# Bank assignment, ternary chunk size, load order and engine shares in an eight-core decoder layer

**Trace summary.** How to read it: one execution, slowest core, us unless ns; L and a number is a source line. 1 busy time by engine, 2 the same in 40 slices (tenths; PEclk the granted TensorE clock), 3 DMA queues, 4 the chain that set the end, 5 groups by cost and what they waited for, 6 DMA issues and landing times.

```text
span 126.7 us, 3303 instructions; the slowest of 8 cores (123.4 to 126.7 us)
## 1 busy us (share of the span) xinstructions
PE 107.6 (85%) x1309; PEld 63.7 (50%) x1309; DVE 92.9 (73%) x197; ACT 68.9 (54%) x128; POOL 31.2 (25%) x51
## 2 busy tenths in 40 slices
PE   5999999999999768999999899989785856579950
PEld 1366664455755433465554456545442413269940
DVE  5763853978988917497798967989999997544541
ACT  4026257786788819478775645875956641015500
POOL 5300110001110420200539103510859020104611
PEclk9999999999999985699999999999999999999997
DMA  3741665018559581734200003150004000000001
GB/s 44 197 129 52 158 151 83 4 19 156 106 142 171 81 151 30 166 99 105 91 4 0 6 0 65 23 92 1 0 5 85 3 3 0 0 5 0 0 0 41
DMA packets 6383, 7.81 MB, mean 62 GB/s; under 512 B 640, under 2 KB 4704, under 8 KB 6368
## 3 DMA queue, kind: packets, MB, share of 16 engines
q0 software_dynamic: 1760, 3.15, 16.4%
q1 hardware_dynamic: 4176, 4.06, 11.1%
q10 hardware_dynamic: 432, 0.39, 1.3%
HBM read 7.41 MB, written 0.13 MB: 60 GB/s over the span
## 4 chain that ended last, share of the span: by engine, by line
PE 58%; DVE 24%; issue 6%; ACT 4%; DMA 4%; POOL 1%; POOLq 0%; SPq 0%; ACTq 0%; DVEq 0%
PE psum L955 11%; PE psum L938 6%; PE psum L959 6%; PE psum L1024 5%; PE psum L1119 4%; PE psum L909 4%; DMA kq<-negT 4%; PE psum L1008 3%; PE psum L1079 3%; PE psum L1017 3%; PE psum L1065 2%; DVE neg_max L731 2%; DVE neg_max L728 2%; PE psum L1031 2%; ACT probs L598 2%
## 5 line engine op out<-in xcount | busy, mean ns | idle before, releaser
L598 ACT ACTIVATE probs<-psum 128x1024 f32<-128x1024 f32 x24 | 24.6, 1024 | 18.3 <-PE psum L970 13.1
L728 DVE TENSOR_REDUCE neg_max<-psum 128x4 f32<-128x1024 f32 x16 | 19.3, 1219 | 8.7 <-PE psum L955 8.7
L970 PE MATMUL psum<-kq 32*128 32x256 f32 x128 | 17.2, 424 | 0.0
L955 PE MATMUL psum<-kq 32*128 32x256 f32 x128 | 17.2, 424 | 0.0
L1065 PE MATMUL psum<-probs,v_aug 128*32 128x256 f32 (+1 forms) x256 | 13.2, 331 | 2.7 <-DVE y_sb L741 2.7
L938 PE MATMUL psum<-mask_b,ident_b 64*64 64x256 bf16 (+2 forms) x96 | 9.9, 282 | 4.0 <-DMA kq<-negT 1.9
L731 DVE TENSOR_REDUCE neg_max<-psum 128x8 f32<-128x1024 f32 x8 | 9.7, 1222 | 4.4 <-PE psum L959 4.3
L909 PE MATMUL psum<-group_b 128*128 128x512 bf16 x37 | 10.6, 441 | 1.6 <-DVE group_b L698 1.5
L955 PEld LDWEIGHTS psum<-kq 32*128 32x128 f32 x128 | 10.2, 194 | 3.4 <-issue 2.9
L471 POOL DMA_DIRECT2D w_sb<-in_w_ffn x6 | 3.2, 538 | 34.3 <-DMA w_sb<-in_w_ffn 14.8
L1065 PEld LDWEIGHTS psum<-probs,v_aug 128*32 128x32 f32 x256 | 6.8, 109 | 8.9 <-DVE y_sb L741 3.3
(11 more groups left out here) (148 smaller groups left out, 214.9 us busy)
## 6 DMA issues: line engine op xcount, KB each, us to landing
w_sb<-in_w_ffn POOLq DMA_DIRECT2D x6, 256.0 KB, 4.0
w_sb<-w_delta POOLq DMA_DIRECT2D x6, 256.0 KB, 3.6
xT<-in_xT SPq DMA_DIRECT2D x4, 256.0 KB, 4.2
x_sb<-in_x SPq DMA_DIRECT2D x4, 256.0 KB, 3.7
ctx_sb<-in_ctx SPq DMA_DIRECT2D x4, 256.0 KB, 2.9
w_third<-in_w_third SPq DMA_DIRECT2D x1, 320.0 KB, 3.3
wqT<-in_w_query SPq DMA_DIRECT2D x2, 128.0 KB, 4.6
kq<-negT SPq DMA_DIRECT2D x16, 2.0 KB
```

Source lines behind the costliest of these rows:

```text
L598: nc.scalar.activation(dst, src, ACT.Exp, scale=SCALE).then_inc(exp_done, 1)
L728: nc.vector.tensor_reduce(to, src.rearrange("p (j v t) -> p j v t", j=2, v=2), AX_X, ALU.max, negate=True).then_inc(max_done, 1)
L955: ins = nc.tensor.matmul(bank(k + j)[:, T * v:T * (v + 1)], q_sb[rows, v, b, m, P:T], k_sb[rows, v, b, m], start=False, stop=True, skip_gr ...
L970: ins = nc.tensor.matmul(bank(k + j)[:, T * v:T * (v + 1)], k_sb[rows, v, b, m, 0:P], q_sb[rows, v, b, m], start=False, stop=True, skip_gr ...
```

**Timings so far.**

| what | value |
|---|---|
| median of 3 runs | 128.67 us (127.82 to 134.31) |
| profiled execution, its own time | 128.52 us |
| its span on the slowest core | 126.7 us (all cores 123.4 to 126.7) |
| TensorE (PE) busy | 107.6 us, 85% |
| VectorE (DVE) busy | 92.9 us, 73% |
| ScalarE (ACT) busy | 68.9 us, 54% |
| GpSimd (POOL) busy | 31.2 us, 25% |
| mean DMA rate | 62 GB/s, 7.81 MB in all |

**Computes.**

```python
# x: (4, 256, 256); 16 heads of 16; 64 latents; hidden width 1024
k_eff = (Wq_w.T @ Wuk_w).reshape(nh, hs, nl)
v_eff = (Wuv_w.T @ Wo_w.T).reshape(nl, nh, hs).transpose(1, 0, 2)
c_kv = x @ Wdkv_w.T
q = heads_of(x @ Wq_w.T)
attn = softmax(causal(einsum(q, k_eff, c_kv) / sqrt(hs)))
y = attn @ c_kv @ v_eff
x1 = layernorm(x + y)
# every core needs max|x1| over all rows and max|ctx| over all of ctx, as one scale each
x2 = layernorm(x1 + dequant(fp8(x1)) @ dequant(fp8(ctx)) + bias)
# ternary weights: groups of 64, scale = mean|w|, q = clip(round(w / scale), -1, 1)
gate, up = split(x2 @ ternary(w_gate_up).T)
h = silu(gate) * up
out = layernorm(x2 + (h * rsqrt(mean(h * h) + eps)) @ ternary(w_proj).T)
```

**Change tried.**

- A score wave may take any pair of banks that starts at an even bank; `q`, `k` and `V` of later batches take one bank each and are copied out by one instruction where two were used.
- `ckv`, `keT` and `veff` are made for 64 partitions once, and not for both halves of 128.
- `PV`, `yT`, `YT` and `norm` go by two groups of heads for each batch, with twice the columns; `YT` has a bank of its own.
- Ternary chunks have 2048 columns (three of them), with one buffer for each intermediate and not two.
- The context is loaded before the first shifted wave; the last two pieces of xT and the rows of x come after the first shift.
- The selection of the core's own rows (`own`) moves from GpSimd to ScalarE and VectorE, and the rounding of the context (`cq`) from GpSimd to VectorE.
- The squares of the first six hidden units are summed on VectorE before TensorE sums them over partitions.

```diff
-WCH = 1024
+WCH = 2048
 NW = WALL // WCH
 WBANK = 512
+W_SUMS = WCH // WBANK
...
-keT:0@6 ckv:0@7 q:0:0@0 keT:1@7 k:0:0@2 k:0:1 q:0:1 SS:0:1@4,2 q:1:0@0 q:1:1 ckv:1@6 SS:2:3@4,2 ckv:2@7 veff@6 wS:0:0@7
-k:1:0@0 M:0@6 SS:4:5@4,2 k:1:1 wS:0:1@7 ckv:3@6 V:0@4 M:1@7 W:6:0@0,2 wS:1:0@6 q:2:0@4 W:7:1@2,0 q:2:1 wS:1:1@7 W:8:2@0,2
-q:3:0@4 q:3:1 wS:2:0@6 W:9:3@2,0 k:2:0@4 wS:2:1@7 k:2:1 W:10:4@0,2 M:2@6 PV:0@7 W:11:5@4,0 YT:0 PV:1@6 W:12:6@2,0 YT:1 M:3@7
-wS:3:0@6 wS:3:1@7 W:13:7@4,0 wS:4:0@6 V:1@2 wS:4:1@7 W:14:8@4,0 PV:2@6 PV:3@7 W:15:9@2,0 k:3:0@4 YT:2 k:3:1 YT:3 W:16:10@0,2
-M:4@6 PV:4@7 wS:5:0@6 W:17:11@4,0 PV:5@6 YT:4 W:18:12@2,0 M:5@7 V:2@4 YT:5 wS:5:1@7 W:19:13@0,2 PV:6@6 W:20:14@4,2 YT:6
-PV:7@7 W:21:15@0,2 ctxmax@6 YT:7 V:3@4 W:22:16@2,0 PV:8@7 M:6@6 W:23:17@4,0 PV:9@6 YT:8 YT:9 M:7@7 TT:18:19@2,4 PV:10@7
-PV:11@6 YT:10 TT:20:21@0,2 YT:11 xoT@7 PV:12@6 TT:22:23@4,0 PV:13@7 YT:12 YT:13 PV:14@6 PV:15@7 YT:14 YT:15
+keT:0@5 ckv:0@3 q:0:0@6 keT:1@5 k:0:0@2 k:0:1 q:0:1 SS:0:1@4,0 ckv:1@6 SS:2:3@2,4 SS:4:5@0,6 k:1:0@3 k:1:1 veff@5 wS:0:0@4
+M:0@2 wS:0:1@1 wS:0:2@3 wS:0:3@0 q:1:0@2 M:1@6 q:1:1 V:0@6 V:1@7 W:6:0@2,4 W:7:1@6,0 W:8:2@2,4 W:9:3@0,6 W:10:4@2,4
+W:11:5@6,0 ckv:2@4 PV:0@5 PV:1@1 wS:1:0@2 M:2@6 YT:0@5 wS:1:1@7 q:2:0@3 wS:1:2@6 YT:1@1 wS:1:3@0 q:2:1 k:2:0@5 k:2:1 q:3:0@4
+M:3@6 q:3:1 W:12:6@6,2 W:13:7@4,0 W:14:8@2,6 W:15:9@4,0 W:16:10@6,2 PV:2@0 ckv:3@1 W:17:11@4,6 k:3:0@0 k:3:1 wS:2:0@2 M:4@3
+PV:3@7 YT:2@3 wS:2:1@6 ctxmax@4 wS:2:2@5 M:5@0 YT:3@2 xoT@3 wS:2:3@6 V:2@7 W:18:12@4,0 W:19:13@2,6 W:20:14@4,0 W:21:15@6,2
+W:22:16@4,0 PV:4@3 M:6@2 W:23:17@6,0 V:3@3 M:7@0 TT:18:19@6,4 PV:5@2 TT:20:21@6,0 YT:4@4 YT:5@5 TT:22:23@6,2 PV:6@0 YT:6@1
+PV:7@6 YT:7@1
...
-ckv:0 keT:0 keT:1 k:0:0 q:0 q:1 ckv:1 wA:0 ckv:2 veff wS:0:0 neg:0 k:1:0 k:1:1 wS:0:1 wA:1 ckv:3 neg:1 V:0 exp:0 wS:1:0 exp:1
-q:2 wS:1:1 wA:2 exp:2 wS:2:0 q:3 exp:3 wS:2:1 k:2:0 k:2:1 neg:2 yT:0 exp:4 exp:5 wA:3 yT:1 exp:6 neg:3 wA:4 wS:3:0 wS:3:1
-exp:7 wS:4:0 V:1 wS:4:1 exp:8 yT:2 yT:3 wA:5 exp:9 k:3:0 k:3:1 neg:4 exp:10 wS:5:0 yT:4 exp:11 yT:5 exp:12 neg:5 V:2 wS:5:1
-exp:13 yT:6 exp:14 yT:7 exp:15 dist:0 V:3 exp:16 yT:8 neg:6 cq yT:9 exp:17 neg:7 exp:18 yT:10 dist:1 exp:19 yT:11 exp:20 xoT
-exp:21 yT:12 exp:22 yT:13 exp:23 yT:14 yT:15 dist:2 whole
+keT:0 ckv:0 keT:1 k:0 q:0 ckv:1 wA:0 k:1 neg:0 veff wS:0:0 wS:0:1 neg:1 wS:0:2 q:1 wS:0:3 V:0 V:1 exp:0 exp:1 exp:2 exp:3
+exp:4 exp:5 wA:1 yT:0 ckv:2 yT:1 neg:2 wS:1:0 wS:1:1 wS:1:2 wS:1:3 q:2 k:2 neg:3 q:3 exp:6 exp:7 own exp:8 exp:9 wA:2 yT:2
+ckv:3 exp:10 exp:11 k:3 neg:4 wS:2:0 yT:3 wS:2:1 neg:5 wS:2:2 wS:2:3 xoT V:2 exp:12 exp:13 dist:0 exp:14 exp:15 exp:16 yT:4
+neg:6 exp:17 V:3 neg:7 cq exp:18 exp:19 yT:5 exp:20 exp:21 dist:1 exp:22 yT:6 exp:23 whole dist:2 yT:7
...
-q:0 k:0:1 max:0 max:1 q:1 max:2 max:3 max:4 max:5 wB:0 wT:0 max:6 wO:0 q:2 max:7 wU:0 wC:0 wB:1 max:8 wT:1 wO:1 q:3 max:9
-wU:1 wB:2 max:10 wT:2 wO:2 wU:2 max:11 norm:0 wC:1 norm:1 max:12 wC:2 max:13 wB:3 wO:3 wT:3 max:14 wU:3 wB:4 max:15 norm:2
-norm:3 wT:4 max:16 wO:4 sta:0 max:17 norm:4 cmax:0 max:18 norm:5 cmax:1 wU:4 cmax:2 cmax:3 max:19 cspread max:20 norm:6 wC:3
-max:21 norm:7 ctxmax wB:5 wC:4 max:22 max:23 norm:8 own sta:1 norm:9 far:0 cq1 wT:5 nrm:0 norm:10 wO:5 norm:11 wU:5 wC:5
-far:1 sta:2 norm:12 norm:13 cq2 gs:13 norm:14 norm:15 gs:15 sta:3 far:2 nrm:1 nrm:2 nrm:3
+q:0 k:0:1 max:0 max:1 max:2 max:3 max:4 cmax:0 max:5 cmax:1 cmax:2 cmax:3 cspread wB:0 max:6 max:7 max:8 max:9 wT:0 max:10
+max:11 wO:0 wU:0 norm:0 wC:0 norm:1 wB:1 wT:1 sta:0 max:12 max:13 max:14 wO:1 max:15 max:16 wU:1 wC:1 max:17 own norm:2
+ctxmax norm:3 wB:2 max:18 max:19 max:20 far:0 nrm:0 max:21 wO:2 max:22 max:23 wT:2 wU:2 wC:2 cq sta:1 norm:4 norm:5 far:1
+nrm:1 sta:2 norm:6 gs:6 norm:7 gs:7 sta:3 far:2 nrm:2 nrm:3
...
-wD:0 wD:1 wD:2 res:0 rs:0 own wD:3 res:1 wD:4 cq res:2 wD:5 rs:1 xoT rs:2 rs:3
+res:0 rs:0 wD:0 res:1 wD:1 wD:2 rs:1 xoT res:2 rs:2 rs:3
...
-        elif kind == "V":
-            use((kind, *n), banks[0], 2)
         elif kind in ("k", "q"):
             if n[1] == 0:
-                use((kind, n[0]), banks[0], 2)
+                use((kind, n[0]), banks[0], 1 if n[0] else 2)
...
-HIDDEN_DVE = (("h", 0), ("h", 1), ("rest", 0), ("h", 2), ("rest", 1), ("lo", 1))
+HIDDEN_DVE = (("h", 0), ("h", 1), ("rest", 0), ("h", 2), ("rest", 1), ("sum", 0), ("sum", 1), ("lo", 1))
 HIDDEN_POOL = (("sq", 0), ("sq", 1), ("lo", 0))
-HIDDEN_PE = (("hi", 0), ("sq", 0), ("hi", 1), ("mid", 0), ("whole", 2), ("sq", 1), ("sq", 2), ("mid", 1), ("lo", 1), ("lo", 0))
-LATE_WEIGHTS = 2
+
+HIDDEN_PE = (("hi", 0), ("hi", 1), ("mid", 0), ("whole", 2), ("mid", 1), ("sum", 0), ("sum", 1), ("sq", 2), ("lo", 1), ("lo", 0))
+LATE_WEIGHTS = 1
...
-        w_abs2 = sb("w_abs2", [P, 2, WCH], BF16)
+        w_abs2 = sb("w_abs2", [P, WCH], BF16)
...
-                "PV": lambda: ((y_done, n + 1),),
-                "wS": lambda: ((wraw_done, 2 * what[1] + n + 1),),
+                "PV": lambda: ((yT_done, n + 1),),
+                "YT": lambda: ((y_done, n + 1),),
...
-            sp.dma_start(xT[:, :, tok(2)], xT_in[2]).then_inc(ld["xT2"], 16)
             sp.dma_start(w_third[:], w_third_in).then_inc(ld["w_third"], 16)
-            sp.wait_ge(ld["w_third"], 16)
-            sp.dma_start(xT[:, :, tok(3)], xT_in[3]).then_inc(ld["xT3"], 16)
+            for n in range(B):
+                sp.dma_start(ctx_sb[:, n], ctx_in[n].rearrange("(k p) n -> p k n", p=P)).then_inc(ld["ctx"], 16)
...
+                    sp.wait_ge(shift_second[0], 64)
+                    for n in (2, 3):
+                        sp.dma_start(xT[:, :, tok(n)], xT_in[n]).then_inc(ld[f"xT{n}"], 16)
                     for n in range(B):
-                        if n:
-                            sp.wait_ge(ld["x"], 16 * n)
                         sp.dma_start(x_sb[:, 2 * n:2 * n + 2], x[n].rearrange("(q p) c -> p q c", p=P)).then_inc(ld["x"], 16)
-                if u == 3:
-                    for n in range(B):
-                        if n:
-                            sp.wait_ge(ld["ctx"], 16 * n)
-                        sp.dma_start(ctx_sb[:, n], ctx_in[n].rearrange("(k p) n -> p k n", p=P)).then_inc(ld["ctx"], 16)
...
-                pool.wait_ge(*((ld["xT2"], 16) if c == 0 else (ld[f"w{c - 1}"], 16)))
+                pool.wait_ge(*((ld["xT1"], 16) if c == 0 else (ld[f"w{c - 1}"], 16)))
...
-                elif kind == "cq":
...
-                elif kind == "own":
...
+                elif kind == "own":
+                    act.wait_ge(ld["flags"], 16)
+                    act.wait_ge(rstd_done, 1)
+                    act.wait_ge(mv_done, QB)
+                    act.wait_ge(resid_done, 1)
+                    for dst, src in ((own_mean[:, 0], meanvar[:, 0, 0:1]), (own_rstd[:, 0], rstd[:, 0:1]), (own_y[:, 0], row_of(y_sb, 0))):
+                        nc.scalar.activation(dst, src, ACT.Copy, scale=half_sb[:, 0:1]).then_inc(own_part_done, 1)
...
-                    copy_out(ckvT[:, n], bank(USES[("ckv", n)][0])[:, 0:T], ckv_in)
+                    act.wait_ge(ckv_full, n + 1)
+                    copy_out(ckvT[:, n], bank(USES[("ckv", n)][0])[0:NL, 0:T], ckv_in)
...
-                    copy_out(yT_sb[:, n % 2], bank(USES[("PV", n)][0])[:, 0:T], yT_done)
+                    copy_out(yT_sb[:, n % 2], bank(USES[("PV", n)][0]), yT_done)
...
-                    if n >= 2:
-                        act.wait_ge(won_done, n - 1)
-                        act.wait_ge(wS_full, 2 * n - 2)
-                    nc.scalar.activation(w_abs2[:, n % 2], w_sb[:, n], ACT.Abs, scale=2.0).then_inc(wabs_done, 1)
+                    if n:
+                        act.wait_ge(won_done, n)
+                        act.wait_ge(wS_full, W_SUMS * n)
+                    nc.scalar.activation(w_abs2[:], w_sb[:, n], ACT.Abs, scale=2.0).then_inc(wabs_done, 1)
...
+                elif step == "sum":
+                    dve.wait_ge(hsq_done[n], 1)
+                    nc.vector.tensor_reduce(h_sq_sum[:, n], units(h_sq, n).rearrange("p (j t) -> p t j", t=P), AX_X, ALU.add).then_inc(hsum_done, 1)
...
                 elif kind == "ckv":
                     k = take(pe, (kind, n))
                     pe.wait_ge(ld["w_latent"], 16)
                     pe.wait_ge(ld[f"xT{n}"], 16)
                     for c in range(CC):
-                        for r in range(2):
-                            ins = nc.tensor.matmul(bank(k)[half(r), 0:T], wdT[:, c, :], xT[:, c, tok(n)], start=(c == 0), stop=(c == CC - 1),
-                                                   skip_group_check=True)
-                            if c == CC - 1:
-                                ins.then_inc(ckv_full, 1)
+                        ins = nc.tensor.matmul(bank(k)[0:NL, 0:T], wdT[:, c, :], xT[:, c, tok(n)], start=(c == 0), stop=(c == CC - 1))
+                    ins.then_inc(ckv_full, 1)
...
-                    nc.tensor.matmul(bank(k + m)[:, 0:T], keT[half(m)], ckvT[half(m), n], start=True, stop=True).then_inc(k_full[m], 1)
```

(122 more changed lines are left out.)

179 lines of the change are left out of this document (84 added, 95 removed).

**Estimate beforehand.** No single engine was taken to hold attention: TensorE busy 85%, VectorE 73%, the chain passing between them and the transfers of the maxima. 128.7 - 4 - 1.5 - 0.5 - 1 + 3 = 124.7 us, range 119.5 to 130.5.

**Effect.** Change in run time: -4.9%.

The changed kernel takes 122.28 us (median of 4 runs, 121.8 to 122.76) against 128.9 us (4 runs) beside it: a ratio of 0.9513, 95% interval 0.9429 to 0.9597. That is faster by 4.9%; the forecast was 124.7 us. Medians here are over all runs of a kernel, while a ratio leaves out slow ones: those over 1.5% above the fastest of their kernel, and those in which one half of the chip ran over 1% longer at a lower clock.

What follows compares the result with a forecast made beforehand.

Steps and rivals of the forecast that it cites:

- the squares: In the tail, squares fall from sixteen instructions, eight of them 0.80 us on the chain, to eight: 0.5 us gained.
- The wait for the transfer of the maxima: After the second batch's maxima, work placed behind the 4.46 us transfer wins back 3 us of wait and 1 us of clock.
- ckv and veff once: Making ckv and veff once, not for both halves, saves 2.4 us of TensorE work, of which 1.5 us was counted.
- The last stretch: End of attention, VectorE busy 9.66 of 10 us: less GpSimd work beside it and half the normalisations, 1 us gained.
- The late start: At the start, the longer first weight chunk, sharing queues with the early context, makes negT and first shifted wave 3 us later.
- the doubled chunk: First weight chunk, twice as long and ahead of the second keys and negT on ScalarE; part of the 3 us loss.

**Why the prediction was right, and where it was not.**

The forecast was 124.7 us, the measured median 122.28; the range held it and the direction was right. It was a sum of five terms; only the smallest, that of the squares, had the right size. A wave here is a group of score products on TensorE; a shifted wave already has the row maximum subtracted, and cannot start before the maxima of its batch have come back by a transfer.

**The main cause.** The change brings 8.0 us between the first shifted wave and the end of the row maximum of the attention's result (74.6 to 66.6 us on two cores at full clock), and on the slowest core 4.2 us are lost again before that wave. Of the 8.0 us, 5.5 lie ahead of the last score maximum, where TensorE is now hardly ever idle: 0.5 of 47.5 us in place of 3.6 of 53.0. Its waits ahead of a wave, for the transfer, for exponentials and maxima that had to empty a bank, fell from 2.7 to 0.5 us. Its busy time fell too, from 49.4 to 47.0 us, with 737 instructions in place of 724. The other 2.5 us are VectorE's, behind the last maximum. Two parts of the change were taken back one by one. With two bank pairs for these waves in place of all four, the same order took 157.25 us, part of it a lower clock, so the free pairs are a condition of the order. With ternary chunks of 1024 columns in place of 2048 it took 126.34 us, so the large chunks carry some 4 us of the gain in the kernel's time. On that variant's least disturbed core the stretch up to the last score maximum took 48.4 us, 0.9 more than 47.5; on its slowest, 53.5 us against 49.4. What free pairs or large chunks alone would give in the old order was not tried.

**The wait for the transfer of the maxima, 4 us, was the slowest core's, and most of the gain came from elsewhere.** The prediction read 4.46 us of transfer and a clock of 0.82 on the slowest core of the kernel before and expected 3 us of wait and 1 us of clock back. On that core TensorE stood 1.9 us for it, and a granted clock of 0.88 made the third batch 19.4 us, where five cores at 1.00 took 17.7 to 17.9: 3.6 us in all, near the forecast. Both are gone: no core of the changed kernel has TensorE waiting for that transfer. But on the seven other cores TensorE had stood at most 1 us for it, at a clock of 1.00, and the 5.5 us above were gained on such a core. From the first shifted wave to the last maximum the slowest cores differ by 7.0 us (56.4 to 49.4), and 4 were forecast. The step that failed is that one wait was priced, and nothing was put down for the other waits of 18 waves nor for TensorE's own busy time. Half as many groups of twice the size make that smaller: two transposes take 0.44 us and four 0.63 us, and from the first shifted wave on the 32 transposes of yT took 6.9 us before and 4.8 after, the 256 products with the values 13.2 and 11.9 us. The gain also shows in another place than the wait: the second batch's stage took 20.1 us before and 20.0 after on the two cores, but with 285 TensorE instructions in place of 239, and the fourth batch's, which lost them, 15.2 and 9.35 us.

**ckv and veff once, 1.5 us, was wrong: it is worth nothing.** The step was to halve a duration because the count of matmuls halves. With both halves of ckv and veff computed again the kernel took 122.08 us, and ckv lasted 1.01 us with eight instructions as with four. The Trainium skill, TensorEngine Tiling (Array Packing), section Tiling Modes, says that tiles of the array work independently and can run their matmuls in parallel. The trace agrees: the two halves wrote to different halves of the partitions, and 1.01 us is the time of one.

**The squares, 0.5 us: right.** From the end of the gate and up products to the end of the squares the chain took 3.57 us before and 3.12 after, with the squares as one group of 0.80 us where there were two of 0.79 and 0.80. The whole tail, from the row maximum of the attention's result to the end, took 22.0 us before and 21.6 on the slowest core after; on two other cores it still took 22.0, as filler matmuls stood on their chain.

**The last stretch, 1 us, was too small: it gave 2.5 us** (21.6 to 19.04 us on undisturbed cores), and VectorE, busy for 18.1 of the 19.04 us, sets its time. With the copies, reciprocals, divisions and additions of two groups split into four again that stretch took 20.28 us, so 1.2 us of the gain are fixed parts of instructions. With the selection of the own rows and the rounding of the context back on GpSimd it took 19.43 us, 0.4 us, and the kernel's time did not tell. The other 0.9 us weren't divided further.

**The late start, 3 us against, was right in its reason and 1.2 us too small.** The first transposed maxima are copied at 23.89 us in place of 20.88, just the 3 us of the forecast, and the first maximum beside a shifted wave is 4.2 us later. What the prediction did not see is that this differs by core: `w_abs`, which takes the absolute values of the first chunk on ScalarE and waits for its landing, starts between 15.3 and 21.4 us; the three cores that start by 17 us end at 115 us, the three that start after 20 at 120 to 121. As the time is that of the slowest core, the tail of this spread is what is paid. With the context loaded late again every core started `w_abs` by 18.0 us, so the context is what makes it late; but the kernel took the same time (122.85 us): waits for the context's scale and a score maximum cost 1.7 us in the last batch, and the context's maxima at least 0.5 us in the third. With the first maxima ahead of the chunk's work in every order the spans closed up to 116.5 to 118.9 us and the kernel took 120.91 us (0.9412 of the kernel before, against 0.9513; the intervals of the two still touch).

**The size of the ternary chunks was counted only as a cost, and is a gain.** The prediction had the doubled chunk in its 3 us against. With chunks of 1024 columns in the new order the kernel took 126.34 us, 3% more, and the first shifted wave came no earlier on the slowest cores (31.8 us against 31.5). None of the loss is VectorE's: its later stages stayed to 0.1 us. Each load waits for the one before it to land, so two small loads need two round trips ahead of work that stands in every engine's path. The Trainium skill, DMA: Bandwidth & Descriptors, section Rules for kernel authors, advises to issue a transfer early, compute, and wait on its semaphore late. No run here issued the loads earlier; the trace shows what the opposite costs. Issued only after the previous landing, the second pair of halves is on the chain for 7.61 and 6.97 us, ScalarE stands 4.58 us for the last, and TensorE 4.1 us for a copy behind it.

The terms as measured on the slowest cores, with the wait and the banks together: +4.2 - 7.0 - 2.5 - 0.5 = -5.8 us of the span, 126.7 to 120.9 us. The forecast of the same sum was -4.0. Misses of 3.0 and 1.5 us on the side of the gain stood against 1.5 us for ckv that never came and 1.2 us more at the start; so part of the nearness of the forecast is luck: they offset each other.

**What to carry to other kernels.**

Before halving a duration because instructions halve, look whether they ran side by side: the chain's count beside its time tells it. When every core runs the same program, compare a wait over all cores and take the worst, and keep work that waits for a large load out of the orders ahead of a short round trip such as a maximum that must come back. A filler moved into a wait shows its gain in the stage it left, so add stages up before judging one. And busy time is not the amount of work: count the instructions beside it, as here it fell with as many of them, by larger groups.

**What the runs showed of the hardware.**

- The same load of the first chunk let its first user on ScalarE start at 15.3 us on one core and 21.4 us on another, in one execution and with the same program; with the context's 1 MB out of the way the range was 15.0 to 18.0 us.
- Past the loads, cores agree to a hundredth of a microsecond: from the first score maximum of the fourth batch to the last it took 9.34 to 9.36 us on all eight cores of the changed kernel and of five of its variants. Stages told differences of 0.4 us that the times, with intervals of 1.7% across, could not.
- With two bank pairs for the waves they started 2.9 us apart; on the slowest core TensorE was busy 6.38 of 10 us, its granted clock stood at 0.50, and the waves spread to 4.5 us apart: a hole cost more than its own length.
- Two groups of two TensorE transposes take 0.44 us each, one group of four 0.63 us.
- A VectorE instruction of 0.69 us (`w_scale`, 128x2048) took 1.76 and 1.80 us where a GpSimd addition of 1.26 us began within 0.1 us of it.
